# Second attention: head sums on half-array ones blocks, normalisation before one output projection

**Trace summary.** The page is one execution under the profiler, slowest core; times in us unless marked ns, Lnnn a source line. Parts: engine busy times, 40 slices in busy tenths (PEclk is TensorE's granted clock), DMA queues, the critical chain, the costliest instruction groups (busy, mean ns, idle before and its releaser), DMA issues. The chain is left out here.

```text
span 3096.6 us, 49361 instructions
## 1 busy us (share of the span) xinstructions
PE 2754.1 (89%) x15616; PEld 1631.4 (53%) x15616; DVE 2261.9 (73%) x3851; ACT 1593.6 (51%) x2652; POOL 825.6 (27%) x735
## 2 busy tenths in 40 slices
PE   4888888887755799999999999999999987999998
PEld 2111111114533466566565665665665656888888
DVE  6999999996666788888888889888888752322222
ACT  2899999995311344444444444444444434444443
POOL 0000000003321544544544435445445320000000
PEclk7899999999887799999999999999999998999999
DMA  5311111100001000000000000000000001000000
GB/s 160 74 32 31 30 30 30 30 0 2 7 8 40 13 17 19 9 19 19 9 19 19 9 19 13 15 19 9 19 19 9 10 1 62 4 8 4 5 4 8
DMA packets 38906, 66.51 MB, mean 21 GB/s; under 512 B 4973, under 2 KB 23542, under 8 KB 38298
## 3 DMA queue, kind: packets, MB, share of 16 engines
q1 hardware_dynamic: 38810, 65.24, 7.5%
HBM read 37.70 MB, written 10.49 MB: 16 GB/s over the span
## 5 line engine op out<-in xcount | busy, mean ns | idle before, releaser
L357 DVE TENSOR_REDUCE s_neg_max<-s_scores 128x1 f32<-128x1024 f32 x512 | 597.5, 1214 | 35.4 <-PE s_scores L298 28.2
L382 ACT ACTIVATE s_exps<-s_scores,s_neg_max 128x1024 f32<-128x1024 f32 x512 | 569.7, 1115 | 58.2 <-DVE s_neg_max L357 54.3
L1274 DVE TENSOR_TENSOR s_exp_sum<-s_exp_sum,s_exps 128x512 f32<-128x512 f32 (+4 forms) x768 | 523.3, 724 | 19.0 <-PE s_outT L1084 14.8
L1173 ACT ACTIVATE s_exps<-s_scoresT 128x512 f32<-128x512 f32 (+3 forms) x640 | 287.1, 473 | 398.5 <-PE s_scoresT L1064 159.3
L298 PE MATMUL s_scores<-s_q_stack,s_k_stack 96*128 96x512 bf16 x1024 | 314.2, 393 | 86.3 <-ACT s_exps L382 49.8
L1232 DVE TENSOR_REDUCE s_max<-s_scores 128x1 f32<-128x132 f32 (+7 forms) x512 | 369.8, 750 | 25.9 <-PE s_scores L1038 20.2
L1063 PE MATMUL s_scoresT<-s_q,s_kHH 128*128 128x512 f32 (+3 forms) x768 | 339.8, 443 | 6.9 <-DMA s_q<-s_max_rows 1.7
L1520 ACT ACTIVATE s_hT<-s_ps_h,s_b 128x512 f32<-128x512 f32 x288 | 192.9, 691 | 225.1 <-PE s_ps_h L1453 224.3
L312 PE MATMUL s_post_acc<-s_exps,s_v_scaled 128*32 128x512 f32 x2048 | 275.9, 612 | 22.5 <-ACT post L372 21.8
L1607 DVE SCALAR_TENSOR_TENSOR s_acc<-s_ps_o,s_gates,s_acc 128x128 f32<-128x128 f32 x256 | 72.0, 344 | 304.1 <-PE s_ps_o L1466 304.1
L1084 PE MATMUL s_outT<-s_exps,s_v 128*64 128x512 f32 (+3 forms) x1280 | 293.6, 493 | 0.0
(11 more groups left out here) (198 smaller groups left out, 4684.0 us busy)
## 6 DMA issues: line engine op xcount, KB each, us to landing
s_h_batch<-hT SPq DMA_DIRECT2D x32, 512.0 KB, 3.3
s_q_stack<-q_parts SPq DMA_DIRECT2D x48, 192.0 KB
s_k_stack<-k_parts SPq DMA_DIRECT2D x48, 192.0 KB
s_w<-qkv_wT SPq DMA_DIRECT2D x32, 192.0 KB, 2.3
k_parts<-s_qk_parts SPq DMA_DIRECT2D x40, 128.0 KB, 2.4
q_parts<-s_qk_parts SPq DMA_DIRECT2D x24, 128.0 KB, 2.4
s_w<-w1T SPq DMA_DIRECT2D x1, 2304.0 KB, 9.0
s_w<-w2T SPq DMA_DIRECT2D x1, 2304.0 KB
```

Of the source, the lines that this page charges most:

```text
L357: nc.vector.tensor_reduce(nm[:, u % RING, h:h + 1], ps[n % RING][:], AX, ALU.max, negate=True).then_inc(max_ready, 1)
L382: nc.scalar.activation(e[:, u % RING, h, :], ps[n % RING][:], ACT.Exp, bias=nm[:, u % RING, h:h + 1], accum_out=den[:, u % RING, h:h + 1]) ...
L1173: nc.scalar.activation(out[:, 0:n_q], stp[r][:, 0:n_q], ACT.Exp, scale=SCALE).then_inc(st_free, 1)
L1274: nc.vector.tensor_tensor(esum[h][c][:, to], esum[h][c][:, to], e[h][RANK[m] % EB][:, of], ALU.add).then_inc(add_done, 1)
```

**Old kernel.**

- time, median of 3 runs: 3103.89 us (3100.96 to 3107.32)
- the profiled execution: 3098.44 us; its span 3096.6 us
- busy in the span: TensorE 89%, VectorE 73%, ScalarE 51%, GpSimd 27%
- first and last reciprocal of the 32 turns (line 1279): 1092.7 and 2544.5 us: 46.8 us a turn
- ScalarE copy of the attention output (line 1184), 64 times: 596 ns each
- GpSimd addition of the two heads (line 1347), 64 times: 1.74 us each, mean
- VectorE reduction of 128x8 elements in PSUM (line 1232): 156 ns
- small DMAs, issue to landing: 1.6 us (`s_router_w`, 4 KB), 2.3 us (`s_w` of this stage, 192 KB)

**Computes.**

```python
h = rms_norm(x, norm_weight)
q, k, v = split_heads(h @ w_qkv.T)            # 4 x 16 heads x 1024 x 64
q, k = apply_rope(q), apply_rope(k)
k, v = concat([pm, k]), concat([pm, v])       # 4 persistent rows ahead
scores = einsum('bhid,bhjd->bhij', q, k) * dim_head ** -0.5
attn = softmax(where(causal, scores, lowest))
out = einsum('bhij,bhjd->bhid', attn, v)
x = layernorm(x + out.reshape(b, n, 1024) @ w_out.T)
```

**Modification.** The sums of a pair are made in 4 matmuls: a block of ones of 64 columns is the stationary operand on each head's half of the array, `esum` moves through, and every one of the head's 64 rows of the result holds its sums, in the layout of the attention output. VectorE takes the reciprocal of this 128 x 512 tile and multiplies the output in PSUM by it into `oT`; ScalarE's copy is gone. One output projection with the plain weights then sums over both heads (128 columns a token tile), and VectorE adds its result to x; GpSimd's additions are gone. The first half of the queries is finished in steps 7 and 9 of the turn, the second half in steps 0 and 2 of the next turn.

```diff
-    TURN_AT, COPY_AT = 10, 9
+    TURN_AT = 10
+    SUMS0_AT, OUT0_AT, SUMS1_AT, OUT1_AT = 7, 9, 0, 2
 # preparation: wo is [P, NP1, D], one DMA, no memset; ones is [P, HD1]
 # TensorE
-            def sums(n):
-                pe.wait_ge(add_done, (n + 1) * NA)
+            def sums(n, c):
+                pe.wait_ge(add_done, n * NA + LAST_ADD[c] + 1)
                 s = sa_use()
                 for h in range(2):
-                    for i in range(NI):
-                        last = nc.tensor.matmul(s[:, (h * NI + i) * ONES:(h * NI + i + 1) * ONES], esum[h][i // TC][:, i % TC * P:(i % TC + 1) * P],
-                                                ones[:], start=True, stop=True)
+                    last = nc.tensor.matmul(s[rows(h), 0:CH], ones[:], esum[h][c][:], start=True, stop=True, skip_group_check=True)
                 last.then_inc(sa_full, 1)
-            def proj_out(n):
-                pe.wait_ge(oT_done, n * 2 + 2)
-                for half in range(2):
-                    s = sa_use()
-                    for t in range(TC):
-                        i = half * TC + t
-                        last = nc.tensor.matmul(s[:, t * 2 * D:(t + 1) * 2 * D], oT[:, i * P:(i + 1) * P],
-                                                wo[:, bass.ds(n % NP1, 1), :, :]...)
-                    last.then_inc(sa_full, 1)
+            def proj_out(n, c):
+                pe.wait_ge(oT_done, n * 2 + c + 1)
+                s = sa_use()
+                for t in range(TC):
+                    last = nc.tensor.matmul(s[:, t * D:(t + 1) * D], oT[c][:, t * P:(t + 1) * P],
+                                            wo[:, bass.ds(n % NP1, 1), :]...)
+                last.then_inc(sa_full, 1)
             def body(n, p, before, ahead):
                 for m in range(NB + 2):
                     ...                                   # scores_t of both heads
+                    if past is not None and m == SUMS1_AT:
+                        sums(past, 1)
                     ...                                   # scores, proj_qk
+                    if past is not None and m == OUT1_AT:
+                        proj_out(past, 1)
+                    if before is not None and m == SUMS0_AT:
+                        sums(before, 0)
+                    if before is not None and m == OUT0_AT:
+                        proj_out(before, 0)
                     ...                                   # pv of both heads
                 ...                                       # proj_v, max_turn(n, 1)
-                if before is not None:
-                    sums(before)
-                    proj_out(before)
 # ScalarE: out_copy(n, c), two copies of 128 x 512 a turn, is gone
 # VectorE, at the same steps; recip() and proj_out() are gone
+            def normalise(n, c):
+                s, use = full()
+                nc.vector.reciprocal(rec[c][:], s[:, 0:CH]).then_inc(sa_free, 1)
+                dve.wait_ge(sa_free, use + 1)
+                dve.wait_ge(pv_done, n * 2 * NB + (2 * TC if c == 0 else 2 * NB))
+                nc.vector.tensor_tensor(oT[c][:], po[c][:], rec[c][:], ALU.mult).then_inc(oT_done, 1)
+            def add_out(n, c):
+                s, _ = full()
+                x = x_tok[:, bass.ds(n // NP1 * NI + c * TC, TC), :]
+                nc.vector.tensor_tensor(x, x, s[:, 0:CH].rearrange("q (t f) -> q t f", f=D), ALU.add).then_inc(sa_free, 1)
 # GpSimd: add_out(), four additions of 128 x 512 a turn, is gone
```

More of the change, by code:

```diff
@@ L818, in attention1 @@
     NA = len(ADDS)
-    ONES = S // (2 * NI)
+    LAST_ADD = [max(a for (m, _, _), a in ADD_OF.items() if BLOCKS[m][0] == c) for c in range(2)]
     EB = 4
@@ L833, in attention1 @@
     QK_AT = {1: 0, 2: 1}
-    TURN_AT, COPY_AT = 10, 9
+    TURN_AT = 10
+    SUMS0_AT, OUT0_AT, SUMS1_AT, OUT1_AT = 7, 9, 0, 2
     STACKS_AT = {-1: [(0, 0), (0, 1)], 0: [(0, 2)], 1: [(0, 3)], 2: [(1, 0)], 3: [(1, 1)], 4: [(1, 2)], 5: [(1, 3)]}
-    SA_USES = 2 * (1 + 2 + 2 * len(USES) + 2 + 1)
+    SA_USES = 2 * (1 + 2 + 2 * len(USES) + 2 + 2)
     ST_USES = 2 * (2 * NB + 2)
@@ L854, in attention1 @@
         w, hb = two("w", [P, 3, P]), two("h_batch", [P, NPM + S])
-        rope, wo = sb("rope", [P, 2, S]), sb("out_w_by_head", [P, NP1, 2, D])
+        rope, wo = sb("rope", [P, 2, S]), sb("out_w", [P, NP1, D])
         t1, sh, qk32 = two("t_cos", [P, S]), two("t_sin", [P, S]), two("qk32_", [P, S])
@@ L865, in attention1 @@
         mt = two("max_rows", [NI, P], F32R)
-        o_tok = two("o_tok", [P, TC, 2, D])
-        rec, ones, oT = sb("recip", [P, NI, 2]), sb("ones", [P, ONES]), sb("oT", [P, S])
+        rec, ones, oT = two("recip", [P, CH]), sb("ones", [P, HD1]), two("oT", [P, CH])
         idb, maskq, maskk = sb("ident_bf", [P, P], BF16), sb("mask_qk", [P, P], BF16), sb("mask_kq", [P, P], BF16)
@@ L871, in attention1 @@
         m_row = [sem("m_row0"), sem("m_row1")]
-        rope_loaded, pm_loaded, wo_zero, wo_loaded = sem("rope_loaded"), sem("pm_loaded"), sem("wo_zero"), sem("wo_loaded")
+        rope_loaded, pm_loaded, wo_loaded = sem("rope_loaded"), sem("pm_loaded"), sem("wo_loaded")
         set_done, parts_done = sem("set_done"), sem("parts_done")
@@ L876, in attention1 @@
         m_done, pv_done, add_done = sem("m_done"), sem("pv_done"), sem("add_done")
-        rec_done, oT_done, x_done, heads_added, pm_done = sem("rec_done"), sem("oT_done"), sem("x_done"), sem("heads_added"), sem("pm_done")
+        oT_done, pm_done = sem("oT_done"), sem("pm_done")
         max_done = sem("max_done")
@@ L887, in _ @@
                 sp.dma_start(pmv[:], d["pm_v"]).then_inc(pm_loaded, 16)
-                sp.wait_ge(wo_zero, 1)
-                for h in range(2):
-                    sp.dma_start(wo[rows(h), :, h, :], d["attn_wT"][rows(h)]).then_inc(wo_loaded, 16)
+                sp.dma_start(wo[:], d["attn_wT"]).then_inc(wo_loaded, 16)
                 sp.wait_ge(rope_loaded, 16)
-                sp.wait_ge(wo_loaded, 32)
+                sp.wait_ge(wo_loaded, 16)
                 sp.wait_ge(pm_loaded, 48)
@@ L910, in _ @@
             def _(dve):
-                nc.vector.memset(wo[:], 0.0).then_inc(wo_zero, 1)
                 nc.vector.memset(ones[:], 1.0)
@@ L953, in pairs, with second @@
             body(None, 0, NPAIR - 1, None)
+        def second(before):
+            if before is None or (isinstance(before, int) and before == 0):
+                return None
+            return before - 1
         def now(eng, x):
@@ L1089, in pv @@
                 last.then_inc(pv_done, 1)
-            def sums(n):
-                pe.wait_ge(add_done, (n + 1) * NA)
+            def sums(n, c):
+                pe.wait_ge(add_done, n * NA + LAST_ADD[c] + 1)
                 s = sa_use()
                 for h in range(2):
-                    for i in range(NI):
-                        last = nc.tensor.matmul(s[:, (h * NI + i) * ONES:(h * NI + i + 1) * ONES], esum[h][i // TC][:, i % TC * P:(i % TC + 1) * P],
-                                                ones[:], start=True, stop=True)
+                    last = nc.tensor.matmul(s[rows(h), 0:CH], ones[:], esum[h][c][:], start=True, stop=True, skip_group_check=True)
                 last.then_inc(sa_full, 1)
-            def proj_out(n):
-                pe.wait_ge(oT_done, n * 2 + 2)
-                for half in range(2):
-                    s = sa_use()
-                    for t in range(TC):
-                        i = half * TC + t
-                        last = nc.tensor.matmul(s[:, t * 2 * D:(t + 1) * 2 * D], oT[:, i * P:(i + 1) * P],
-                                                wo[:, bass.ds(n % NP1, 1), :, :].rearrange("q o h f -> q (o h f)"), start=True, stop=True)
-                    last.then_inc(sa_full, 1)
+            def proj_out(n, c):
[3 more added lines that the diff above has]
+                    last = nc.tensor.matmul(s[:, t * D:(t + 1) * D], oT[c][:, t * P:(t + 1) * P],
+                                            wo[:, bass.ds(n % NP1, 1), :].rearrange("q o f -> q (o f)"), start=True, stop=True)
+                last.then_inc(sa_full, 1)
             def body(n, p, before, ahead):
                 uses = {}
+                past = second(before)
                 for m in range(NB + 2):
@@ L1129, in body @@
                     max_turn(n, 1)
-                if before is not None:
-                    sums(before)
-                    proj_out(before)
+                else:
+                    sums(before, 1)
+                    proj_out(before, 1)
             for t in range(2):
@@ L1160, in exps @@
                 if j == 0:
-                    wait_if(act, rec_done, n)
+                    wait_if(act, oT_done, n * 2 + c - 1)
                     out = esum[h][c]
@@ L1179, in max_rows @@
                 nc.scalar.activation(mt[h][:], stp[r][0:NI, 0:P], ACT.Copy, scale=-1.0).then_inc(st_free, 1)
[L1181 to L1184, removed]
             def body(n, p, before, ahead):
@@ L1193, in body @@
```

(27 more changed lines are left out.)

**Predicted.** The prediction took TensorE to bound the kernel: 3104 us, less 94 for its saved work, plus 44 for the row's wait, plus 8 for VectorE waits, less 2 for preparation and drain, gives 3060 us, 8 times in 10 between 3028 and 3095.

**Outcome.** Change in run time: +7.8%.

The changed kernel takes 3346.32 us (median of 4 runs, 3339.29 to 3347.49), the kernel before 3103.8 us beside it: a ratio of 1.0776, 95% interval 1.0757 to 1.0795. It is slower by 243 us, and the range of the prediction ended at 3095 us.

The account below looks back on a forecast made before the run.

Parts of the forecast that it names:

- What bounds the stage: Where the change acts, TensorE was taken as the bound: busy 194.1 of 200 us, VectorE 168.2, at nearly full clock.
- TensorE's work: In each of 32 turns, cheaper sums and projection were to save TensorE 2.9 us, 94 us in all.
- one half's projection and its sums: On TensorE each turn, for both halves: sums 2.0 us, projection as eight 128-column matmuls 1.9 us.
- the price of VectorE's six new passes over 512 columns: VectorE gains six passes a turn at about 0.66 us, 4.0 us, and loses 2.8 us of removed work.
- that VectorE costs time only once it is full: VectorE, some 91% busy of a 45 us turn, was to set the time only on becoming the bound.
- The strongest way to a slower kernel: VectorE's reciprocal at eight cycles an element: two cost 8.8 us a turn, near 3205 us; any slowdown over 0.2%: 0.11.
- The wait for the second head's maxima row: TensorE, before the second head's transposed scores, waits about 1.4 us a turn for the row's DMA, 44 us in all.
- The allowance of 8 us for more waits on VectorE: Added to the forecast time: 8 us over the whole run for further waits on VectorE.
- GpSimd's additions were said to share VectorE's time: GpSimd's additions, said to share VectorE's time, go with the change; no size was given.

**Why the prediction was wrong.**

The main cause of the slower kernel is the reciprocal of 128 x 512 elements on VectorE, 3.35 us each, twice a turn, 214 us in the run. With a copy in its place and nothing else changed the kernel took 3099.6 us against 3346.3 us: 247 us, more than the whole loss of 243.

- **What bounds the stage** (TensorE, busy 194 of 200 us) was read rightly for the kernel before, and TensorE's work fell as forecast. I forecast 94 us less of it; with the copy in place of the reciprocal its busy time over the stage fell by 92 us. The two parts differ a little from their estimates: one half's projection and its sums take about 1.1 and 0.9 us at full clock, against a forecast 0.95 and 1.0.
- **The step that failed is the price of VectorE's six new passes over 512 columns.** I gave all six 0.66 us, 4.0 us a turn. Four cost about that (0.68 to 0.69 us), the two reciprocals 3.35 us each, so the six are 9.4 us a turn. I set that price by an argument that could not carry it: a reciprocal of 8 columns took 156 ns, as a reduction of 8 columns does. At 6.25 us per thousand columns, 8 columns add 50 ns, and rows so short differ by as much through what the engine did before: of the two reciprocals of 8 columns, one right behind the other, the first took 208 ns and the second 156, and with a long reciprocal put right ahead of both they took 150 and 152.
- **A second step failed with it: that VectorE costs time only once it is full.** With 9.4 us in place of 4.0 my own sum gives VectorE 46.0 us a turn, still under the 46.8 us of the kernel before, so the right price alone would not have forecast a loss; the turn grew by 7.8 us. The strongest way to a slower kernel was named, a reciprocal of several cycles an element, and a dear reciprocal is what happened, with a chance of 0.11 given to any slower kernel; but its time was too low for the same reason. At eight cycles an element, 4.4 us each, I gave 3205 us, from the turn at which VectorE would be full. The reciprocal is shorter than that (3.35 us) and the time is 141 us longer, while VectorE is busy 1437 of 1793 us, 80%. (Two figures there were a little high: VectorE's row of 168.2 us in 200 gives 90% of a 45 us turn and 48.0 us for that rival, where I wrote 91% and 48.7.) VectorE works in program order, and TensorE needs from it, several times a turn, a score buffer that stands behind the reciprocal. With the input copied out first, so that the score buffer was held for 0.69 us in place of 3.35, the kernel took 3471.8 us; with two idle reciprocals in the kernel before, 3272.9 us; with the reciprocal over half the columns, 3221.7 us, the middle. What costs is VectorE's time in its program order, and in the changed kernel by more than one us for one: 171 us of added work (64 x 2.67 us) cost 247, and 44 us more, the copies, cost a further 126. In the kernel before, 214 us of it cost 166.
- **The factor above one has a second part, the clock.** In the changed kernel TensorE's granted clock over the stage is 0.90, with the copy 0.98. The same 7334 matmul records were busy 1510.0 and 1385.3 us, so 125 us are the slower matmuls and 122 us are new idle time. In one turn, right behind a wait of 1.80 us and behind two of 1.12 and 2.67 us, the mean granted clock of 4 and 3 us is 0.57, and four matmul records that take 1.08 us took 1.98. With the input copied out first the clock of the stage is 0.84, and of what that kernel lost against the change 90 us are the same records at the lower clock and 40 us idle time. The Trainium skill ("TensorE: Matmul & The Clock Gate", section "Part 1: The HAM clock gate (the "warmup" mystery)") says that the array's clock is gated by how busy it has been, throttled by default and released by activity; by that rule, this trace agrees in that the clock fell behind idle stretches. I had no term for it.
- **The wait for the second head's maxima row** was forecast at 44 us, and measured at 54 us in each kernel of the new order that leaves it uncovered. With the sums put between the two heads' first scores the time fell by 30 us, from 3099.6 to 3069.8 us. The mechanism was right, its size a fifth too small: the row landed 2.6 us after the turning of the maxima, as forecast, but TensorE was through with the first head's scores 0.8 us after the turning and not 1.2.
- **The allowance of 8 us for more waits on VectorE** was too small even without the reciprocal, so that the kernel with the copy, too, lies above the stated range (3099.6 against 3095 us). With the copy TensorE still waited 46 us for score buffers ahead of the output projections (37.6 and 8.5 us): the change makes four uses of the two buffers where there were three, and puts them among the maxima. That, with the row's wait, is why removing 92 us of work from the bounding engine left a kernel with the copy at 0.998 of the time before: 95 us of idle time came back.
- **GpSimd's additions were said to share VectorE's time, with no size given.** With them gone VectorE's passes that the change leaves alone took 48 us less in the stage: with the copy in place of the reciprocal the new passes less the removed ones come to 41 us more, and yet VectorE was busy 1265 us against 1272. The 64 subtractions of the rotation, for one, took 1721 ns each before and 1256 after.

The Trainium skill ("VectorE: DVE Perf Modes", section "First, the fixed hardware budget") says that the reciprocal is an iterative divide with a repeat count of 8. That it is much dearer than an addition, this case's traces show; the factor they show is 6: 6.25 ns for each further column against 1.04 ns for a product of two tensors (1225 ns for 1024 columns, 692 for 512).

What stays open: how the 247 us would divide if the clock were held at full speed. The busy and idle times above are an account of what happened, not a run without the clock's fall. It is open too why the idle reciprocals cost less in the kernel before (166 us for 214) than the needed ones in the changed kernel.

**What to carry to other kernels.**

Before an elementwise operation is moved from a reduced layout to a full one (here from 16 columns a turn to 1024), take its price from a row of the same operation at a like size; a row of a few columns is nearly all fixed cost and proves nothing. Where two engines pass buffers back and forth in program order, an engine at 80% can still set the time, so price an added operation by the wait that stands behind it, not by the idle share. And when work is taken out of the bounding engine's order, look at what it covered: here it covered the 2.6 us from the turning of the maxima on TensorE to the landing of their row, and small work moved back into that gap was won in full.

**What the runs showed of the hardware that was not expected.**

- The VectorE reciprocal in float32 takes 1752 ns for 128x256 and 3352 ns for 128x512, so 6.25 ns a column and about 0.15 us fixed; from SBUF it is the same as from PSUM (3353 and 3352 ns). A copy of 128x512 from PSUM is 685 ns.
- Short waits of TensorE can cost twice. In a turn of the changed kernel a wait of 1.80 us was followed by 4 us at a mean clock of 0.57, and with the copy in place of the reciprocal the same wait by 4 us at 0.62; single waits of 1.26 us (changed kernel) and 1.33 us (with the copy) were followed by 4 us at full clock. 64 copies more on VectorE (44 us) made the whole kernel 126 us slower, its clock over the span falling from 0.916 to 0.878.
- An operation of VectorE took longer beside additions on GpSimd. In one turn of the kernel before a subtraction of 64 x 1024 elements on VectorE took 2.21 us while GpSimd added, and one of those additions of 128 x 512 took 2.25 us where the others took 1.28; the next such subtraction, with GpSimd idle, took 1.22 us. No run isolates this.
